# Routing weights spread over partitions by DMA instead of by selector matmuls, and a later start of the first batch's down products

## The diff under test

The selector and its matmuls go, and with them ScalarE's copies. `W` now transposes the single-precision weights into a bank of their own (the bank that the selector's result had), ScalarE copies the 16 rows to SBUF, and SyncE issues one DMA for each routed chunk, which reads two of these rows 64 times each into one of six slots (four of them in the tensor `xf`, two new). The fronts of the next batches (norm, routing, `W`) stand one step earlier. In the first batch of f0 the transpose `W` moves from step 2 to step 7, `weigh` and `dn` of its chunks stand up to eight chunks behind `up`, and the products of f0 go round nine slots instead of three.

```diff
-        cbs = [xf[:, S * i:S * i + S] for i in range(2)]
+        cwb = [xf[:, S * i:S * i + S] for i in range(4)] + [cwb_own[:, S * i:S * i + S] for i in range(2)]
...
+        ring0 = [act[:, i, :] for i in range(3)] + [pair[:, S * i:S * i + S] for i in range(4)] + \
+                [xd[:, :, :].rearrange("p t r -> p (t r)")[:, S * i:S * i + S] for i in range(2)]
...
-        put("f0", 2, "W", ST_F0, 0)
-        for b in range(1, B):
+        put("f0", 7, "W", ST_F0, 0)
+        front("f0", 0, ST_F0, 1, L0_SECOND)
+        for b in range(2, B):
             front("f0", NK * (b - 1), ST_F0, b, L0_FRONT)
...
+        def weighs_at(s, i):
+            if s or i >= 14:
+                return [i] if i < NF else []
+            return {0: [0], 8: [1, 2], 9: [3, 4], 10: [5, 6], 11: [7, 8], 12: [9, 10, 11], 13: [12, 13]}.get(i, [])
+
+        def downs_at(s, i):
+            if s or i >= 15:
+                return [i - 2] if i >= 2 else []
+            return {2: [0], 9: [1, 2], 10: [3, 4], 11: [5, 6], 12: [7, 8], 13: [9, 10], 14: [11, 12]}.get(i, [])
...
+            def weights_in(s, b, chunks):
+                for k in chunks:
+                    m = NC * (B * s + b) + k - 1
+                    sp.wait_ge(*spread(B * s + b, 1))
+                    if m >= CW_BUFS:
+                        sp.wait_ge(cw_done, m - CW_BUFS + 1)
+                    rows = cwt[b % 2][2 * k - 2:2 * k, :]
+                    sp.dma_start(cwb[m % CW_BUFS], rows.unsqueeze(1).broadcast_to([2, I0, S])).then_inc(cw_in[m % CW_BUFS], 16)
+
+            for b in range(B - 1):
+                weights_in(0, b, range(1, NK))
+            weights_in(0, B - 1, range(1, 7))
             rows_out(0)
+            weights_in(0, B - 1, range(7, NK))
...
+                if g == NG - 2:
+                    weights_in(1, 0, range(1, 7))
             max_in(NG - 1)
             sp.wait_ge(pv_done, TB * NG)
             sp.dma_start(stage, w1).then_inc(in_w1, 16)
...
+                        weights_in(1, b, range(7, NK))
+                        if b + 1 < B:
+                            weights_in(1, b + 1, range(1, 7))
...
             def weigh(s, i):
                 if i % NK == 0:
                     return
-                n = NF * s + i
                 m = weighed(s, i)
-                pool.wait_ge(mul_done, n + 1)
-                pool.wait_ge(cb_read, m + 1)
-                pool.tensor_tensor(act[:, n % 3, :], act[:, n % 3, :], cbs[m % 2], ALU.mult).then_inc(cw_done, 1)
+                pool.wait_ge(mul_done, NF * s + i + 1)
+                pool.wait_ge(cw_in[m % CW_BUFS], 16 * (m // CW_BUFS + 1))
+                a = slot_of(s, i)
+                pool.tensor_tensor(a, a, cwb[m % CW_BUFS], ALU.mult).then_inc(cw_done, 1)
...
-            def weights_out(s, i):
-                m = weighed(s, i)
-                sc.wait_ge(cb_done, m + 1)
-                if m >= 2:
-                    sc.wait_ge(cw_done, m - 1)
-                sc.copy(cbs[m % 2], CB).then_inc(cb_read, 1)
...
-                pe.matmul(CB, sel[:, P * (k - 1):P * k], cwt[b % 2][:, :], start=True, stop=True).then_inc(cb_done, 1)
```

More of the change, by code:

```diff
@@ L37 @@
 W_PARTS = ((2048, 2320), (0, 1024), (1024, 2048))
-SEL_N = NC * P
+CW_BUFS = 6
 Q_OFF, K_OFF, V_OFF, O_OFF, A_OFF, X_OFF, G_OFF, PJ_N = 0, 128, 256, 384, 512, 640, 768, 776
@@ L99, in build @@
         act = sb("act", [P, 3, 512])
-        sel = sb("sel", [P, SEL_N], F32R)
-        cwx = sb("cwx", [P, TB, P], F32R)
-        cwt = [sb(f"cwt{i}", [P, S], F32R) for i in range(2)]
+        cwx = sb("cwx", [P, TB, P])
+        cwt = [sb(f"cwt{i}", [E0, S]) for i in range(2)]
+        cwb_own = sb("cwb_own", [P, 2 * S])
         sig = sb("sig", [P, TB * E0])
@@ L111, in build @@
         tsum = sb("tsum", [P, 3, TB])
-        cw = sb("cw", [P, TB, E0])
         qrow = [sb(f"qrow{i}", [P, S], F32R) for i in range(2)]
@@ L189, in build @@
         dn_done, y_read = sem("dn_done"), sem("y_read")
-        in_sel, sel_ready, cwx_zero = sem("in_sel"), sem("sel_ready"), sem("cwx_zero")
-        cb_done, cb_read = sem("cb_done"), sem("cb_read")
+        cwx_zero = sem("cwx_zero")
+        wt_done, wt_read, cw_in = sem("wt_done"), sem("wt_read"), [sem(f"cw_in{i}") for i in range(CW_BUFS)]
         routed, sig_done = sem("routed"), sem("sig_done")
@@ L231, in front @@
                 put(key, i + n, name, st, b)
-        L0_FRONT = [(0, "S"), (1, "A"), (2, "T"), (3, "R"), (4, "r0"), (5, "r1"), (6, "r2"), (6, "r3"), (7, "r4"),
-                    (8, "W")]
+        L0_FRONT = [(-1, "S"), (0, "A"), (1, "T"), (2, "R"), (3, "r0"), (4, "r1"), (5, "r2"), (5, "r3"), (6, "r4"),
+                    (7, "W")]
+        L0_SECOND = [(3, "S"), (4, "A"), (7, "T"), (8, "R"), (8, "r0"), (9, "r1"), (10, "r2"), (10, "r3"), (11, "r4"),
+                     (11, "W")]
         L1_FRONT = [(0, "S"), (2, "A"), (3, "T"), (4, "R1"), (5, "m1"), (6, "C"), (7, "m2"), (7, "m3")]
@@ L257, in build @@
         front("at", NU - 60, ST_F1, 0, [(3 * n, name) for n, (_, name) in enumerate(L0_FRONT)])
+        def weighs_at(s, i):
[6 more added lines that the diff above has]
+            return {2: [0], 9: [1, 2], 10: [3, 4], 11: [5, 6], 12: [7, 8], 13: [9, 10], 14: [11, 12]}.get(i, [])
         for b in range(1, B):
-            front("f1", NK * (b - 1), ST_F1, b, L0_FRONT)
+            front("f1", NK * (b - 1) + (b == 1), ST_F1, b, L0_FRONT)
         for b in range(B - 1):
@@ L300, in build @@
                         norms.append(op[1:])
-                    if op[0] in ("T", "R", "W", "R1", "C", "V", "Q", "K", "M", "OT", "FT", "PO", "YT"):
+                    if op[0] == "W" and key != "at":
+                        plan_pe.append(op)
+                    elif op[0] in ("T", "R", "W", "R1", "C", "V", "Q", "K", "M", "OT", "FT", "PO", "YT"):
                         use(*op)
                 if key in ("f0", "f1"):
-                    if 1 <= i <= NF and (i - 1) % NK:
-                        plan_pe.append(("pick", int(key[1]), i - 1))
                     if i < NF:
                         plan_pe.append(("up", int(key[1]), i))
-                    if i >= 2:
-                        plan_pe.append(("dn", int(key[1]), i - 2))
+                    for n in downs_at(int(key[1]), i):
+                        plan_pe.append(("dn", int(key[1]), n))
                 if key == "at":
@@ L342, in weighed, with slot_of, spread @@
             return NC * (B * s + i // NK) + i % NK - 1
+        def slot_of(s, i):
+            return ring0[i % 9] if s == 0 else act[:, (NF + i) % 3, :]
+        def spread(n, read):
+            if n == B:
+                return (misc_free if read else misc), at["W", ST_F1, 0] + 1
+            return (wt_read if read else wt_done), n + (n < B)
         def router_tiles(st, b):
@@ L358, in _ @@
                 sp.dma_start(stage[:, first:end], wup[:, first:end]).then_inc(in_wup[n], 16)
-            sp.dma_start(stage[:, W_N:W_N + SEL_N], wup[:, W_N:W_N + SEL_N]).then_inc(in_sel, 16)
             sp.dma_start(vec[:, :], vecs).then_inc(in_v, 16)
@@ L457, in _ @@
             pool.memset(empty[:, R_TOK:R_TOK + 1], 2.0 * E1 * CAP).then_inc(empty_set, 1)
-            pool.memset(cwx[:, :, :].bitcast(F32), 0.0).then_inc(cwx_zero, 1)
+            pool.memset(cwx[:, :, :], 0.0).then_inc(cwx_zero, 1)
             pool.memset(qrow[0][:, :].bitcast(F32), 0.0).then_inc(qrow_zero, 1)
@@ L523, in _ @@
                     besides(key, i)
-                    if key in ("f0", "f1") and i < NF:
-                        weigh(int(key[1]), i)
+                    if key in ("f0", "f1"):
+                        for n in weighs_at(int(key[1]), i):
+                            weigh(int(key[1]), n)
                     if key == "f0" and i == 20:
@@ L604, in besides @@
                     if name == "W":
-                        sc.wait_ge(misc, at[op] + 1)
-                        sc.copy(cwt[n % 2][:, :], MB).then_inc(misc_free, 1)
+                        w = (B if st == ST_F1 else 0) + n
+                        sc.wait_ge(*spread(w, 0))
+                        if w >= 2:
+                            sc.wait_ge(cw_done, NC * (w - 1))
+                        sc.copy(cwt[n % 2][:, :], (MB if op in at else CB)[0:E0, :]).then_inc(spread(w, 1)[0], 1)
                     if name == "V":
@@ L688, in _ @@
                         split_hi(w1h[:, c], stage[:, c], in_w1, 16)
-                    if key == "f0" and i == 1:
-                        sc.wait_ge(in_sel, 16)
-                        sc.copy(sel[:, :], stage[:, W_N:W_N + SEL_N]).then_inc(sel_ready, 1)
                     if key in ("f0", "f1"):
-                        if 1 <= i <= NF and (i - 1) % NK:
-                            weights_out(int(key[1]), i - 1)
                         if i < NF:
@@ L819, in weights @@
                 link(v.reciprocal(tsum[:, 2, :], tsum[:, 1, :]))
-                link(v.scalar_tensor_tensor(cw[:, :, :], r3, 2.5, tsum[:, 2, :].unsqueeze(2).broadcast_to([P, TB, E0]),
```

(49 more changed lines are left out.)

## The computation

```python
cw = (jax.nn.one_hot(topk_idx, E) * topk_w[..., None]).sum(1)      # 16 experts, 4 of them kept
hg = jnp.einsum('nh,eih->nei', xf, Wg)
hu = jnp.einsum('nh,eih->nei', xf, Wu)
act = jax.nn.silu(hg) * hu
y = jnp.einsum('nei,ne,ehi->nh', act, cw, Wd)
shared = jax.nn.silu(xf @ Ws_g.T) * (xf @ Ws_u.T) @ Ws_d.T
return x + y + shared
```

## Baseline

| | before |
|---|---|
| median of the runs | 661.02 us |
| profiled execution, its own time | 662.01 us |
| span of its trace | 660.2 us |
| TensorE matmul busy | 503.2 us (76%) |
| VectorE busy | 414.1 us (63%) |
| ScalarE busy | 286.5 us (43%) |
| GpSimd busy | 221.7 us (34%) |
| mean granted TensorE clock | 0.88 |

### One profiled run, no edit

How to read it: one execution, slowest core, us unless ns; L and a number is a source line. 1 busy time by engine, 2 the same in 40 slices (tenths; PEclk the granted TensorE clock), 3 DMA queues, 4 the chain that set the end, 5 groups by cost and what they waited for, 6 DMA issues and landing times. The chain is left out here.

```text
span 660.2 us, 9323 instructions
## 1 busy us (share of the span) xinstructions
PE 503.2 (76%) x3104; PEld 377.8 (57%) x3104; DVE 414.1 (63%) x1255; ACT 286.5 (43%) x504; POOL 221.7 (34%) x239
## 2 busy tenths in 40 slices
PE   3699997959988979899988996968825926154493
PEld 2488886825434535544537885857725914154493
DVE  5777775276765775787725785964455736685481
ACT  4356453414544554656576464543412305510130
POOL 2144452411221221222232443635440541327144
PEclk9799999987999998999999997989956977555597
DMA  8940001304314223322106000000012120111200
GB/s 298 381 110 1 1 0 50 119 24 145 96 50 144 74 74 101 93 62 84 33 19 255 0 17 2 30 4 29 5 41 71 38 89 0 32 33 48 75 26 29
DMA packets 35999, 45.92 MB, mean 70 GB/s; under 512 B 4754, under 2 KB 21680, under 8 KB 35696
## 3 DMA queue, kind: packets, MB, share of 16 engines
q1 hardware_dynamic: 33904, 41.50, 20.1%
q0 software_dynamic: 2048, 3.83, 1.8%
HBM read 24.52 MB, written 14.81 MB: 60 GB/s over the span
## 5 line engine op out<-in xcount | busy, mean ns | idle before, releaser
L479 POOL TENSOR_TENSOR act<-act,xf 128x512 f32<-128x512 f32 x64 | 84.6, 1322 | 132.7 <-ACT xf L585 109.8
L848 DVE TENSOR_REDUCE tile_max<-ps 128x4 f32<-128x512 f32 x160 | 104.3, 684 | 35.8 <-PE ps L1218 17.9
L835 DVE TENSOR_TENSOR act<-sil,ps 128x512 f32<-128x512 f32 x72 | 49.2, 683 | 68.6 <-ACT sil L578 68.3
L1178 PEld LDWEIGHTS ps<-wds,act 128*128 128x128 f32 x576 | 77.5, 196 | 9.1 <-POOL act L479 2.8
L594 ACT ACTIVATE arena_f<-ps 128x512 f32<-128x512 f32 x112 | 62.4, 599 | 40.7 <-PE ps L1234 40.3
L1178 PE MATMUL ps<-wds,act 128*128 128x128 f32 x576 | 77.9, 279 | 2.4 <-POOL act L479 2.4
L1234 PE MATMUL ps<-arena_r,krow 128*128 128x512 f32 x160 | 73.2, 466 | 0.2
L1218 PE MATMUL ps<-arena_r,qrow 128*128 128x512 f32 x160 | 70.8, 452 | 1.4 <-DVE xs L840 1.1
L578 ACT ACTIVATE sil<-ps 128x512 f32<-128x512 f32 x72 | 43.0, 598 | 53.0 <-PE ps L1101 52.9
L1117 PE MATMUL ps<-cst,xn 128*128 128x128 f32 x96 | 20.1, 347 | 59.4 <-DVE xn L747 56.9
L1099 PE MATMUL ps<-xh,wuh 128*128 128x512 f32 x144 | 59.6, 414 | 0.0
(11 more groups left out here) (194 smaller groups left out, 1095.6 us busy)
## 6 DMA issues: line engine op xcount, KB each, us to landing
arena_r<-qrow SPq DMA_DIRECT2D x2, 2048.0 KB, 17.7
arena_f<-in_w SPq DMA_DIRECT2D x2, 2048.0 KB, 10.0
qrow<-q_rows SPq DMA_DIRECT2D x16, 192.0 KB
arena_r<-k_rows SPq DMA_DIRECT2D x64, 48.0 KB
krow<-k_rows SPq DMA_DIRECT2D x16, 192.0 KB
arena_r<-q_rows SPq DMA_DIRECT2D x64, 48.0 KB
disp<-empty SPq DMA_DIRECT2D x2, 1056.0 KB, 15.5
xd<-disp SPq DMA_DIRECT2D x16, 132.0 KB, 2.4
```

The lines of the kernel that those rows point to most:

```text
L479: pool.tensor_tensor(act[:, n % 3, :], act[:, n % 3, :], cbs[m % 2], ALU.mult).then_inc(cw_done, 1)
L835: v.tensor_tensor(act[:, n % 3, :], sil[:, n % 2, :], GU[n % 2][:, 1, :], ALU.mult).then_inc(mul_done, 1)
L848: v.tensor_reduce(tile_max[g % 2][:, t, k, :], src, X, ALU.max).then_inc(max_done, 1)
L1178: ins = pe.matmul(YF[b % 2][:, P * j:P * j + P], act[:, n % 3, P * j:P * j + P], wds[:, (k - 1) % NK, :], start=(k == 0 and j == 0), stop= ...
```

## Forecast, written ahead of the run

TensorE bounds the first expert stage before the change; afterwards two DMA engines at 5.5 us a chunk would. 661 us plus 69 (first expert stage) plus 30 (second) gave 760 us, range 632 to 1,010.

## Measured

Change in run time: +62.5%.

The changed kernel takes 1,074.85 us (median of four runs, 1,074.2 to 1,077.45) against 661.95 us for the kernel before: a ratio of 1.6254, with a 95% interval of 1.6193 to 1.6314. The profiled execution took 1,074.73 us and has a span of 1,072.7 us, 412.5 us more than before.

What follows compares the result with a forecast made beforehand.

Steps and rivals of the forecast that it cites:

- six slots hide a delay and not a rate: Expert stages: slots cannot hide 5.5 us a chunk, over twice TensorE's 2.2 us; slower was given 0.70.
- only two engines carry the transfer: Each chunk's weight DMA: work dealt out by its two source rows, so two engines at 47.6 GB/s together.
- the time of a chunk: Weight DMA in the expert stages: 262 KB at 47.6 GB/s, 5.5 us a chunk, one after the other.
- The case that both share one path of one engine's rate: Weight DMA: neighbouring source rows share one path, a chunk takes near 11 us, kernel over 1,000 us; no separate chance given.
- The terms of the sum: Kernel before at 661 us, plus 69 in the first expert stage, plus 30 in the second: 760 us.
- A third term: Between the expert stages: six chunks of the second stage loaded ahead, with no cost to the attention in the sum.
- each stage's selectors: Expert stages: removing selector matmul and copy saves 32 x 0.31 = 10 us in the first, at most that in the second.
- 5 us for the first batch: First expert stage: idle 3.05 us before the first weight transpose and half-speed matmuls around it, filled with up products.
- the strongest other side: Weight DMA spreads over all 16 engines, lands in about 3 us, slots hide it: 635 us; faster was given 0.28.

## Afterwards

### Why the prediction was wrong

The change replaces a selector matmul and a copy for each routed chunk of an expert stage by a DMA that reads two weight rows 64 times each. Forecast were 760 us (632 to 1,010); measured were 1,075.

**The main cause.** The two weight rows of a chunk lie in neighbouring partitions, and the DMA engines get both together at little more than the rate of one engine. At 26 to 28 GB/s a chunk's 256 KB take about 10 us, where TensorE needs less than 2.5. With the two rows moved 64 partitions apart, and nothing else of the transfer changed, a chunk took 5.34 us and the kernel 799 us; with each row laid down eight times, 16 partitions apart, it took 670.5 us. With one transfer for each row, 87% of the DMA engines' time was occupied instead of 12%, and the rate only rose from 27 to 33 GB/s (990 us): more engines helped little where the source did not deliver. Only neighbours and distances of 16 and 64 partitions were tried, so how many neighbours share the limit stays open, as does the step from 27 to 33 GB/s.

**What held.** That the kernel becomes slower, since six slots hide a delay and not a rate; and that only two engines carry the transfer: the DMA share in the first stage is 0.12, two of sixteen. The Trainium skill, "DMA: Bandwidth & Descriptors", section "Why a DMA increments its semaphore by 16 and not by 1", lets the slowest dimension of both patterns choose the number of engines. The trace agrees: 0.12 for two source rows, 0.87 when the outermost count became 64.

**The step that failed: the time of a chunk.** It was worked out as 5.5 us, from 23.8 GB/s for each of two engines, and that rate came from transfers between full tiles, whose sources lie in 128 partitions. It is right for two engines, 5.34 us as soon as the rows lie apart, but it is not what neighbouring rows give. The case that both share one path of one engine's rate was named, near 11 us and over 1,000 us, and then left outside a range that ended at 1,010. None of the rows it drew on had a transfer with so few source partitions, so none could choose between the two; the range had to reach past both. The Trainium skill, "SBUF — State Buffer", section "Door 1: The DMA port swizzle (why `[64,N]` ≈ `[32,N]`)", has partitions 0 to 3 behind one port with 27.6 GB/s measured, and partition 64 on another port. The 26 to 28 GB/s here, and the near doubling to 50 GB/s with the rows 64 apart, agree with it; the 33 GB/s of the run with one transfer for each row lie above its figure, and no run explains them. By this page the slower case was the one to expect.

**The terms of the sum.** The first expert stage ended 222 us later, not 69: 32 chunks of about 10 us from the first weights on. Its start was set too early as well: the sum lets the transfers begin at 24 us, where the weights were transposed before, but the change moves that transpose to a later step, and the first transfer was issued at 36.4 us. The second took 136 us longer, not 30. A third term was put at nothing: the six transfers loaded ahead were counted as free, but the attention became 55 us longer. The first six transfers of the second stage stand in SyncE's order ahead of inputs of the attention's last two head groups, and TensorE stood 56.3 us in one gap until these had landed. The terms scale with the time of a chunk: with rows apart the stage ends moved by 84, 21 and 31 us, which make up the 799 us. The 5.5 us of the forecast would therefore have given near 800 us, not 760: the late start (15 us) and the attention (21 us) lie between.

**The gain on the other side was too large as well.** Forecast were 10 us for each stage's selectors and 5 us for the first batch. With an eighth of the bytes, so that the transfers no longer bind, the kernel took 651.0 us, 10 us less than before. The chunk did shrink from 2.52 to 2.29 us in the first stage, but that stage ended at 136.6 us, as before: in the new order of the first batch TensorE runs ahead and then waits, busy 12.0 us from 40 to 60 us instead of 18.9. The waits point to the next batch's norm on VectorE: its four scalings took 4.97 us beside weighted products in a row on GpSimd, against 1.11 us in the changed kernel, where GpSimd was idle beside them, and no wait of GpSimd before 62 us ended on a weight transfer. This was read from the waits; the parts of the new order were not tried alone. The selector's going saved 0.23 us a chunk, not 0.31; the second expert stage became 8.6 us shorter, near the 10 us forecast. So the 635 us named as the strongest other side was out of reach of this schedule; with each row read from eight partitions and all bytes moved the kernel still took 1.4% more than before.

### What to carry to other kernels

A broadcast by DMA from a few SBUF rows is priced by its source: count how many partitions it reads, how near they lie, and the bytes read over again, before counting engines or slots. Compare the resulting time of a transfer with the step of the loop; slots only hide what is shorter than the step. And look at what else the same engine issues behind such transfers: here they held up the attention's inputs, and TensorE with them, for 56 us.

### What the runs showed of the hardware that was not expected

- Two neighbouring partitions gave 26 to 28 GB/s to DMA reads for two engines, and 33 GB/s when the DMA engines were occupied to 0.87; the same two engines moved 50 GB/s from two partitions 64 apart.
- A DMA engine counts as busy while it gets little: a share of 0.87 stood beside 33 GB/s, where the first loads of the same kernel show nine tenths beside some 320 GB/s.
- Behind the first two slow transfers an issue on SyncE took 9 to 10 us (17.55 and 20.79 us for two) instead of 0.6 us (1.28 us for the two before), and held back everything issued behind it.
- Four scalings of 128x128 on VectorE took 1.11 us with GpSimd idle, 2.16 us beside one GpSimd product of two 128x512 tiles, and 4.97 us beside such products in a row.
